# A graph attention block: masked steep scores first, then a fused sum and row minimum, half tiles early, and drain sums on GpSimd

### What does this kernel compute?

```python
def norm_relu(x):                      # over the 128 features
    return maximum(layernorm(x, eps=1e-5), 0)

def gat(h, W, a, adj):                 # one graph layer
    h = h @ W
    s1, s2 = h @ a[:F], h @ a[F:]
    e = leaky_relu(s1[:, :, None] + s2[:, None, :], 0.2)
    e = where(adj > 0, e, -inf)        # -inf, -1e9 or -9e15, by layer
    return softmax(e, axis=-1) @ h

x = x + L0(norm_relu(x), adj)          # attention of 4 heads in 8 key chunks, layer norm
x = x + elu(gat(norm_relu(x), W, a, adj))                       # L1
x = x + gat(norm_relu(x), W, a, adj)                            # L2
h = norm_relu(x)                                                # L3
o = relu(h @ mlp1_w + mlp1_b)                                   # 256 wide
o = elu(elu(gat_without_mask(o, W_fc, a_fc))) + o
o = relu(o @ mlp2_w + mlp2_b)                                   # 128 wide
x = x + relu(elu(elu(gat(o, W_hand, a_hand, adj))) + o)
```

### Which lines change?

With nbias = 0 where there is an edge and very large elsewhere, the first wide pass now makes the steep part y = max(s2, -s1) - nbias without a reduction, and the second makes t = -0.8 (y + s2 / 4) with its row minimum, which is the bias of the exponential directly; the exponential's scale is -1. The two small operations for the shift and two of the columns beside H go. s2 / 4 is a tile of its own: VectorE makes its left half, ScalarE its right half. The left halves of y for tiles 0 and 1 are made ahead of the stage, when half of s2 is there. In the hand layer the order of the s2 parts changes and H of the first pair is made sooner. In the drain the sums of tiles 1, 3 and 5 go to GpSimd, and VectorE's order is new.

```diff
@@ -45,7 +45,7 @@
 EDGES_AT = {0: (2,), 1: (3, 4), 2: (5,), 3: (6,), 4: (7,)}
 W2 = 2 * F
 GATS = 3
-HAND_S2 = ((7, 0, 2), (1, 4, 7), (7, 2, 4), (2, 7, 8))
+HAND_S2 = ((7, 0, 2), (1, 2, 4), (7, 4, 7), (2, 7, 8))
 HAND_H_BANKS = (3, 7, 1, 2)
 EAGER = 5
 LN_EPS = 1e-5
...
@@ -53,12 +53,13 @@
 STEEP = 1.0 - SLOPE
 FAR = 1.0e30
 LOWEST = -3.0e38
+HIGHEST = 3.0e38
 CLIP = 10.0
 LOWEST_WEIGHT = math.exp(-2.0 * CLIP)
 SCORE_SCALE = 1.0 / math.sqrt(D)
 
-S1, MINUS_S1, STEEP_S1 = F, F + 1, F + 2
-FE = F + 3
+MINUS_S1 = F
+FE = F + 1
 
 
 def layout(widths):
...
@@ -309,35 +308,42 @@
         self.scalar_H(act, p)
 
 
-    def vector_max(self, dve, t):
-
+    def scalar_quarter(self, act):
+
+        act.wait_ge(self.s2_made, PAIRS)
+        act.activation(self.m["s2quarter"][:, HALF:N], self.s2row[:, HALF:N], ACT.Copy, scale=0.25).then_inc(self.quarter_made, 1)
+
+    def vector_steep(self, dve, t, cols=slice(0, N)):
+
+        dve.scalar_tensor_tensor(out=self.m["y"][:, t % 2, cols], in0=self.s2row[:, cols],
+                                 scalar=self.H[:, t, MINUS_S1:MINUS_S1 + 1], in1=self.nbias[:, t, cols],
+                                 op0=ALU.max, op1=ALU.subtract).then_inc(self.steep_made, 1)
+
+    def vector_early(self, dve):
+
+        half = slice(0, HALF)
+        dve.wait_ge(self.s2_made, PAIRS // 2)
+        dve.wait_ge(self.H_made, 1)
+        dve.wait_ge(self.w["nbias_made"], NT)
+        self.vector_steep(dve, 0, half)
+        dve.tensor_scalar(self.m["s2quarter"][:, half], self.s2row[:, half], 0.25, None,
+                          ALU.mult).then_inc(self.quarter_made, 1)
+        self.vector_steep(dve, 1, half)
+
+    def vector_scores(self, dve, t):
         if t == 0:
             dve.wait_ge(self.s2_made, PAIRS)
-            dve.wait_ge(self.w["nbias_made"], NT)
         if t >= 2:
             dve.wait_ge(self.t_made, t - 1)
-        dve.tensor_tensor_reduce(self.m["y"][:, t % 2, :], self.s2row[:], self.nbias[:, t, :], 0.25, LOWEST,
-                                 ALU.subtract, ALU.max, self.u[:, t:t + 1]).then_inc(self.y_max, 1)
-
-    def vector_shift(self, dve, t):
-
-        dve.wait_ge(self.y_max, t + 1)
-        dve.wait_ge(self.H_made, t // 2 + 1)
-        one = slice(t, t + 1)
-        dve.scalar_tensor_tensor(out=self.below[:, one], in0=self.u[:, one], scalar=-4.0 * SLOPE,
-                                 in1=self.H[:, t, STEEP_S1:STEEP_S1 + 1], op0=ALU.mult,
-                                 op1=ALU.add).then_inc(self.below_made, 1)
-
-    def vector_scores(self, dve, t):
-        one = slice(t, t + 1)
+            dve.wait_ge(self.H_made, t // 2 + 1)
+        self.vector_steep(dve, t, slice(HALF if t < 2 else 0, N))
+        if t == 0:
+            dve.wait_ge(self.quarter_made, 2)
         if t >= 2:
             dve.wait_ge(self.pr_made, t - 1)
-        dve.scalar_tensor_tensor(out=self.m["t"][:, t % 2, :], in0=self.s2row[:],
-                                 scalar=self.H[:, t, MINUS_S1:MINUS_S1 + 1], in1=self.m["y"][:, t % 2, :],
-                                 op0=ALU.max, op1=ALU.add).then_inc(self.t_made, 1)
-        dve.wait_ge(self.below_made, t + 1)
-        dve.scalar_tensor_tensor(out=self.shift[:, one], in0=self.u[:, one], scalar=-4.0, in1=self.below[:, one],
-                                 op0=ALU.mult, op1=ALU.min).then_inc(self.shift_made, 1)
+        dve.wait_ge(self.steep_made, t + 3)
+        dve.tensor_tensor_reduce(self.m["t"][:, t % 2, :], self.m["y"][:, t % 2, :], self.m["s2quarter"][:], -STEEP, HIGHEST,
+                                 ALU.add, ALU.min, self.minus_max[:, t:t + 1]).then_inc(self.t_made, 1)
 
     def vector_rden(self, dve, t):
         dve.wait_ge(self.pr_made, t + 1)
...
@@ -358,14 +364,30 @@
             dve.wait_ge(self.rest_made, t + 1)
             dve.scalar_tensor_tensor(out=self.x[:, t, :], in0=m["part"][:, t, :], scalar=-1.0, in1=self.x[:, t, :],
                                      op0=ALU.add, op1=ALU.add).then_inc(self.x_out, 1)
+
+    def by_gpsimd(self, t):
+
+        return t % 2 == 1 and t < NT - 1
+
+    def vector_sum(self, dve, t):
+        dve.wait_ge(self.exp2_made, t + 1)
+        dve.wait_ge(self.rest_made, t + 1)
+        dve.tensor_tensor(self.m["part"][:, t, :], self.m["part"][:, t, :], self.m["ev"][:, t, :],
+                          ALU.add).then_inc(self.sum_made, 1)
+
+    def gpsimd_sum(self, pool, t):
+        pool.wait_ge(self.exp2_made, t + 1)
+        pool.wait_ge(self.rest_made, t + 1)
+        pool.tensor_tensor(self.m["part"][:, t, :], self.m["part"][:, t, :], self.m["ev"][:, t, :],
+                           ALU.add).then_inc(self.odd_sum_made, 1)
+
+    def vector_hand_x(self, dve, t):
+        if self.by_gpsimd(t):
+            dve.wait_ge(self.odd_sum_made, t // 2 + 1)
         else:
-            dve.wait_ge(self.exp2_made, t + 1)
-            dve.wait_ge(self.rest_made, t + 1)
-            dve.tensor_tensor(m["part"][:, t, :], m["part"][:, t, :], m["ev"][:, t, :],
-                              ALU.add).then_inc(self.sum_made, 1)
-            dve.wait_ge(self.sum_made, t + 1)
-            dve.scalar_tensor_tensor(out=self.x[:, t, :], in0=m["part"][:, t, :], scalar=0.0, in1=self.x[:, t, :],
-                                     op0=ALU.max, op1=ALU.add).then_inc(self.x_out, 1)
+            dve.wait_ge(self.sum_made, t // 2 + 1 if t < NT - 1 else HALF_TILES + 1)
+        dve.scalar_tensor_tensor(out=self.x[:, t, :], in0=self.m["part"][:, t, :], scalar=0.0, in1=self.x[:, t, :],
+                                 op0=ALU.max, op1=ALU.add).then_inc(self.x_out, 1)
 
     def vector_cut(self, dve, t):
         dve.wait_ge(self.ev_made, t + 1)
...
@@ -373,10 +395,8 @@
 
     def vector_hand(self, dve):
 
-
+        self.vector_early(dve)
         for t in range(NT):
-            self.vector_max(dve, t)
-            self.vector_shift(dve, t)
             self.vector_scores(dve, t)
             if t >= 1:
                 self.vector_rden(dve, t - 1)
...
@@ -384,20 +404,26 @@
             if t == NT - 3:
                 self.vector_rden(dve, NT - 1)
             self.vector_cut(dve, t)
-        for t in range(3):
-            self.vector_finish(dve, t)
-        self.vector_cut(dve, NT - 2)
-        for t in range(3, NT - 1):
-            self.vector_finish(dve, t)
-        self.vector_cut(dve, NT - 1)
-        self.vector_finish(dve, NT - 1)
+        self.vector_sum(dve, 0)
+        self.vector_hand_x(dve, 0)
+        self.vector_sum(dve, 2)
+        self.vector_cut(dve, 6)
+        self.vector_hand_x(dve, 1)
+        self.vector_hand_x(dve, 2)
+        self.vector_sum(dve, 4)
+        self.vector_hand_x(dve, 3)
+        self.vector_hand_x(dve, 4)
+        self.vector_cut(dve, 7)
+        self.vector_hand_x(dve, 5)
+        self.vector_sum(dve, 6)
+        self.vector_hand_x(dve, 6)
+        self.vector_sum(dve, 7)
+        self.vector_hand_x(dve, 7)
 
     def vector(self, dve, before, after):
 
         for t in range(NT + 6):
             if t < NT:
-                self.vector_max(dve, t)
-                self.vector_shift(dve, t)
                 self.vector_scores(dve, t)
             if 1 <= t <= NT:
                 self.vector_rden(dve, t - 1)
...
@@ -469,10 +494,9 @@
     def scalar_exp(self, act, t, turns=1):
         m = self.m
         act.wait_ge(self.t_made, t + 1)
-        act.wait_ge(self.shift_made, t + 1)
         if t >= 3:
             act.wait_ge(self.turn_done, turns * (t - 2))
-        act.activation(m["pr"][:, t % 3, :], m["t"][:, t % 2, :], ACT.Exp, bias=self.shift[:, t:t + 1], scale=STEEP,
+        act.activation(m["pr"][:, t % 3, :], m["t"][:, t % 2, :], ACT.Exp, bias=self.minus_max[:, t:t + 1], scale=-1.0,
                        accum_out=self.den[:, t:t + 1]).then_inc(self.pr_made, 1)
 
     def scalar_evacuate(self, act, t):
...
@@ -572,14 +596,14 @@
 
         if self.kind != "hand":
             pe.wait_ge(self.H_made, PAIRS)
-        for made, count in ((self.t_made, 1),) if self.kind == "hand" else ((self.y_max, 1), (self.t_made, 1)):
+        for made, count in ((self.t_made, 1),) if self.kind == "hand" else ((self.steep_made, 3), (self.t_made, 1)):
             pe.wait_ge(made, count)
             for j in range(WARM):
                 pe.transpose(self.turned(0)[:, 0:P], self.w["ident"], self.w["ident"])
 
     def tensor_fill(self, pe):
 
-        pe.wait_ge(self.y_max, 2)
+        pe.wait_ge(self.steep_made, 4)
         for j in range(WARM):
             pe.transpose(self.turned(1)[:, 0:P], self.w["ident"], self.w["ident"])
 
...
@@ -910,11 +934,13 @@
         self.scalar_o2T(act, 2)
         self.scalar_o2T(act, 3)
         hand.scalar_hand_s2(act, 0)
+        hand.scalar_hand_H(act, 0)
         hand.scalar_hand_s2(act, 1)
         self.scalar_o2T(act, 4)
         hand.scalar_hand_s2(act, 2)
         hand.scalar_hand_s2(act, 3)
-        for p in range(PAIRS):
+        hand.scalar_quarter(act)
+        for p in range(1, PAIRS):
             hand.scalar_hand_H(act, p)
```

(34 more changed lines are left out.)

### Where does the old version spend its time?

One profiled execution on the slowest core, in us unless ns is written; L12 is line 12 of the kernel. 1 busy time (PEld: TensorE's weight loads), 2 busy tenths in 40 slices (PEclk: granted clock), 3 DMA queues, 4 the chain that ended last, 5 costly groups with the idle time before them and its releaser, 6 DMA issues.

```text
span 242.1 us, 4750 instructions; the slowest of 8 cores (241.5 to 242.1 us)
## 1 busy us (share of the span) xinstructions
PE 219.4 (91%) x1706; PEld 168.7 (70%) x1706; DVE 190.3 (79%) x492; ACT 163.4 (67%) x297; POOL 26.1 (11%) x58
## 2 busy tenths in 40 slices
PE   6798999989889898789997799999999999889990
PEld 6543432435354596589995599988888888679990
DVE  2599898999999797699995999970696634599955
ACT  2248999678888566569975588965404324779992
POOL 1510026000001023000031000130000000000050
PEclk9999999999999999999999999999999999999999
DMA  5897354100034300000000000000000000000002
GB/s 130 244 320 265 109 173 133 44 3 0 3 106 145 100 3 0 0 3 0 3 3 1 0 3 0 3 1 0 4 0 0 0 3 0 0 1 3 0 3 87
DMA packets 4759, 11.46 MB, mean 47 GB/s; under 512 B 384, under 2 KB 2432, under 8 KB 4608
## 3 DMA queue, kind: packets, MB, share of 16 engines
q1 hardware_dynamic: 4736, 11.16, 15.2%
HBM read 10.63 MB, written 0.52 MB: 46 GB/s over the span
## 4 chain that ended last, share of the span: by engine, by line
PE 47%; DVE 25%; issue 14%; ACT 9%; DMA 2%; POOL 1%; DVEq 0%; ACTq 0%; POOLq 0%; SPq 0%
PE psum L933 11%; DVE gat_y L319 7%; PE psum L614 6%; PE psum L1258 5%; PE psum L1286 3%; PE psum L1281 3%; PE psum L605 3%; PE psum L766 3%; ACT att_wt L1343 3%; DVE att_wt L1456 2%; DVE ln_stats L118 2%; DMA x<-in_x 2%; PE psum L728 2%; DVE gat_t L335 2%; PE psum L1173 1%
## 5 line engine op out<-in xcount | busy, mean ns | idle before, releaser
L1456 DVE SCALAR_TENSOR_TENSOR att_wt<-att_wt,clip_high 128x1024 f32<-128x1024 f32 x32 | 37.9, 1225 | 2.7 <-ACT att_wt L1343 2.7
L1343 ACT ACTIVATE att_wt<-psum,bounds 128x1024 f32<-128x1024 f32 x32 | 33.9, 1113 | 6.4 <-PE psum L1258 6.4
L933 PE MATMUL psum<-fc_H,clip_high 128*128 128x257 f32 x128 | 29.4, 380 | 0.0
L933 PEld LDWEIGHTS psum<-fc_H,clip_high 128*128 128x128 f32 x128 | 23.7, 190 | 3.2 <-issue 0.2
L319 DVE CUSTOM_DVE_ANT_0 gat_y<-gat_s2row,nbias 128x1024 f32<-128x1024 f32 x16 | 19.3, 1209 | 4.2 <-ACT gat_s2row L300 4.2
L475 ACT ACTIVATE gat_pr<-gat_t,gat_shift 128x1024 f32<-128x1024 f32 x16 | 18.4, 1149 | 5.8 <-DVE gat_shift L339 5.7
L335 DVE SCALAR_TENSOR_TENSOR gat_t<-gat_s2row,gat_H,gat_y 128x1024 f32<-128x1024 f32 x16 | 20.4, 1277 | 0.0
L1258 PE MATMUL psum<-att_qT,att_kT 32*128 32x256 f32 (+1 forms) x192 | 18.3, 480 | 1.8 <-ACT att_wt L1343 1.7
L139 POOL TENSOR_TENSOR ln_rstd<-ln_var_eps,minus_half 128x2 f32<-128x2 f32 (+1 forms) x13 | 10.2, 788 | 83.3 <-DVE ln_var_eps L126 83.3
L567 PE MATMUL psum<-ident,gat_pr 128*128 128x128 f32 x128 | 16.8, 274 | 1.9 <-ACT gat_pr L475 1.9
L879 ACT ACTIVATE fc_ev<-psum,fc_rden 128x256 f32<-128x256 f32 x8 | 3.8, 474 | 20.3 <-DVE fc_rden L827 20.3
(11 more groups left out here) (178 smaller groups left out, 434.7 us busy)
## 6 DMA issues: line engine op xcount, KB each, us to landing
adj<-in_adjT SPq DMA_DIRECT2D x8, 512.0 KB, 7.8
adj<-in_adj SPq DMA_DIRECT2D x8, 512.0 KB, 4.0
later<-in_later SPq DMA_DIRECT2D x1, 1421.5 KB, 14.5
x<-in_x SPq DMA_DIRECT2D x2, 256.0 KB, 3.9
out_x<-x SPq DMA_DIRECT2D x4, 128.0 KB, 1.8
first<-in_first SPq DMA_DIRECT2D x1, 257.0 KB, 4.4
```

The source lines that it names most:

```text
L933: last = pe.matmul(self.acc(t), self.prT[:, j, t * P:(t + 1) * P], self.H[:, j, 2:W2 + 3], start=(j == 0), stop=(j == NT - 1))
L1343: act.activation(self.wt[:, u % WT_RING, 2 * p:2 * p + 2, :], self.scores[:, 2 * p:2 * p + 2, :], ACT.Exp, bias=self.w["minus_clip"][:], s ...
L1456: dve.scalar_tensor_tensor(out=wt, in0=wt, scalar=LOWEST_WEIGHT, in1=high, op0=ALU.max, op1=ALU.min).then_inc(self.wt_made, 1)
```

### How fast was the old version?

| | before |
|---|---|
| time, median of 3 (lowest to highest) | 243.76 us (243.71 to 243.86) |
| the profiled execution: its time | 243.94 us |
| its span, slowest core (all cores) | 242.1 us (241.5 to 242.1) |
| busy: TensorE, VectorE, ScalarE, GpSimd | 91%, 79%, 67%, 11% |
| chain that ended last | PE 47%, DVE 25%, issue 14%, ACT 9%, DMA 2% |
| granted TensorE clock, by core | 0.993 to 0.999 of full speed |
| first graph layer, first wide pass | 99.00 us |
| second graph layer, first wide pass | 132.69 us |
| hand layer, first wide pass | 209.23 us |

### What was expected?

The prediction took TensorE, ScalarE and VectorE as balanced at 2.66 us a tile, so only the beat's start counts. Terms 1.3 + 0.9 + 0.5 + 0.7 = 3.4 us took 243.8 to 240.3 us, range 239.3 to 241.8.

### What happened to the run time?

The edit saved 1.5% of the run time.

| | before | after |
|---|---|---|
| time, median (lowest to highest) | 243.75 us (243.71 to 243.86) | 240.17 us (240.03 to 240.24) |
| ratio to before | | 0.9846, 95% interval 0.9834 to 0.9858 |
| span of the slowest core | 242.1 us | 238.4 us |
| busy: TensorE, VectorE, ScalarE, GpSimd | 91%, 79%, 67%, 11% | 92%, 80%, 69%, 10% |

A forecast was written before the change was run, and what follows sets the result against it.

The forecast's parts named there:

- early half tiles: Start of each masked layer: two half passes and a half copy (about 1.7 us) fit into VectorE's 2.12 us idle.
- First layer: First graph stage: TensorE's beat begins with tile 1's weights, so the whole earlier start counts, 1.3 us.
- Second: Second graph stage: half an evacuation of tile 0 stands ahead of tile 1's exponential, so only tile 0's 0.9 us.
- tile 0's own gain: Start of a stage: tile 0 has its scores about 0.8 us earlier; the second stage's term counts it as 0.9.
- Hand layer: Last stage: ScalarE's copies and a filler stand ahead, so tile 1's transposes come only about 0.5 us earlier.
- the drain: End of kernel: VectorE loses three 0.29 us sums; last cut about 1.2 us earlier, remaining sums give some back: 0.7 us.
- The filler: Last stage: 1.04 us of filler ahead of tile 1's transposes, which therefore come only about 0.5 us earlier.
- The way to slower: Reduction over a just written tile stalls; VectorE's beat 2.66 to about 2.9 us, costing 5 us, about 245 us; slower 0.04.

### Why was the prediction right, and which of its steps were not?

The forecast was 240.3 us, from a gain of 3.4 us (taken from 243.76 us that makes 240.4); measured were 240.17 us and 3.6 us (ratio 0.9846, interval 0.9834 to 0.9858). The kernel is faster mainly because two half passes of VectorE, made while it waited for the second half of s2, let the steady beat begin earlier in each of the three masked layers: 2.0 us by the traces.

**The main cause, early half tiles, held.** The prediction said that the three engines are balanced at 2.66 us a tile, that a shorter steady tile therefore gives nothing, and that only an earlier start of the beat counts. VectorE's tile went from 2.66 to 2.63 us, and TensorE's stayed at 2.66 us from one tile's transposes to the next. With the two early half passes undone and the rest of the change kept, the kernel took 242.79 us, ratio 0.9949, which gives back 2.5 of about 3.7 us. The halves themselves are 2.0 of them (1.06, 0.52 and 0.41 us in the three layers' traces), the rest two delays on VectorE that came in with that kernel, 0.2 us at the end of the first layer and 0.31 in the fc layer. With the fused form alone (no halves, old drain; the s2 quarter and the new product order of the hand layer kept) it took 243.38 us, ratio 0.9979. There the beat still began about 0.22 us earlier in each layer, 0.66 us in all, which the two delays hide in large part. So the traces' sum is 2.0 (halves) + 0.66 (the rest of the change, at the starts) + 0.34 (GpSimd's root, below) + 0.79 (drain) - 0.05 (fc layer) = 3.7 us. The prediction did not price what the form gives at the starts apart from the halves.

**The stages.** First layer: 1.3 us foreseen, 1.62 us found, of which 1.28 us are the start (tile 1's transposes came at 6.69 us after VectorE's first pass inside the layer, now at 5.41 us). Second: 0.9 foreseen, 0.75 found. ScalarE's copy of half of tile 0's transposed weights stands ahead of tile 1's exponential as foreseen. What was too large is tile 0's own gain, put at 0.8 us in one sentence of the prediction and at 0.9 in the sum: its exponential now starts 2.17 us after the first pass in place of 2.79, 0.62 us earlier, and tile 1's 0.74 us earlier. Tile 0's reduction, VectorE's second wide pass, starts 0.90 us after the half pass that it reads (131.01 to 131.91), where an independent operation follows such a half pass after 0.66 us (128.80 to 129.46). Hand layer: 0.5 foreseen, 0.62 found. Tile 0's transposes come no earlier (6.95 us after the fc layer's last g2T, before 6.91), and tile 1's 0.48 us earlier (8.75 and 9.23 us), as the prediction had it; the rest is the next interval, 2.66 us in place of 2.80.

**The missed step: 0.35 us at the end of the first layer.** GpSimd's last reciprocal root started 0.66 us after VectorE's add of epsilon began, now 0.31 us after. This was the same on all eight cores, and it has nothing to do with scores. The change also removed six small operations from GpSimd's setup; with six such operations put back into an unread tile the root started 0.67 us behind again and the layer took 32.43 us in place of 32.07. The prediction put nothing on these operations. They lie off the path and ended 90 us earlier; what matters is that they are there. "Runtime: NRT & Kernel Launch" of the Trainium skill, section on instruction fetch mechanics, says that an engine's instructions are fetched in blocks and that crossing a boundary is "mostly hidden". A boundary that moved by six instructions would fit what was measured; no view here shows the fetch itself, so that much is argued.

**The right size with the wrong reason: the drain.** The prediction put 0.7 us on VectorE losing three sums of 0.29 us to GpSimd, so that the last cut can come 1.2 us earlier, of which the remaining sums give some back. The drain gave 0.79 us in the trace (the cut came 1.17 us earlier behind the first sum, and what follows it takes 1.44 us in place of 1.01), and with the old drain the kernel took 241.1 us. But with the new order and all eight sums on VectorE it took 240.3 us, ratio 0.9845, the same as the changed kernel. The move to GpSimd is worth nothing: GpSimd takes 0.60 us for the first such sum (0.96 us for the other two together) where VectorE takes 0.29, and VectorE then waits for it. "GPSIMD Engine Reference" of the Trainium skill, section 3.1, has a two-input add about twice as long on GpSimd; this trace agrees. What counts is the new order on VectorE. The cut of the last tile no longer queues behind seven finished tiles: it starts 0.34 us after that tile's first exponential ended (234.04 to 234.38), before 1.47 us (237.13 to 238.60). Behind the late cut VectorE also waited 0.47 us for the tile's second exponential, and this wait is gone, which is the larger part of the 0.68 us that the order gave with all sums on VectorE. How the rest splits was not tested.

**The filler**, eight transposes whose result nobody reads, in front of tile 1's transposes in the hand layer was named as the limit there, and in the kernel after they do follow it without a gap. Without it the layer was 0.27 us shorter (24.44 us), not the 0.5 us that I expected before that run: the exponentials, held up by two copies on ScalarE and by VectorE behind them, follow closely.

**The way to slower**, a stall of the reduction over a just written tile, exists but is small. The reduction starts 1.41 us after the pass that it reads, where before an operation that did not read the wide pass ahead of it started after 1.19 us; two narrow operations gone from each tile pay for it.

### What carries over to other kernels?

Where several engines run at the same beat, price a change by when the beat begins and when it ends, not by what it takes off one engine: here a VectorE tile shortened by 0.03 us left TensorE's beat at 2.66 us, and two half passes moved into an idle 2.1 us, in three layers, gave 2.0 us. In a drain, look first at where the last tile's operation stands in the queue; try the new order alone before moving work to a slower engine. Read the traces stretch by stretch between fixed points, as the time of a whole kernel can't resolve 0.3 us; and when a part of a change is taken out, look whether the time came back where that part acts.

### What did the runs show of the hardware that was not expected?

- A start delay of 0.35 us can come and go with a few instructions more or fewer ahead on an engine. On GpSimd this was tested alone: 0.31 or 0.67 us from the add of epsilon to the root, with six operations fewer or more. On VectorE two such delays showed, on all eight cores, in both kernels without the early halves, and neither in the kernel before nor in the changed one. One is at the end of the first layer, where VectorE had run two operations fewer than in the changed kernel: the add of epsilon started 0.76 us after the aggregation (121.06 to 121.82), in the changed kernel 0.41 us (120.01 to 120.42). The other is in the fc layer, where it had run four fewer: the reduction that opens that layer's factors started 0.63 us after ScalarE's copy of the columns began (169.70 to 170.33), in the changed kernel 0.28 us (167.97 to 168.25). These were not tested alone. They are 0.2 and 0.31 of the 2.5 us that the halves seemed to give.
- A VectorE pass that reads the pass just ahead of it, and waits for its semaphore, started 0.1 to 0.2 us later than an independent one. Start to start behind a 128x1024 pass: 1.19 us for an independent operation in the kernel before (100.35 to 101.54), 1.31 us for the reduction of tile 1 with the halves undone, where it has that wait alone (101.51 to 102.82), and 1.41 us in the steady tiles, where a wait for ScalarE stands there too. "VectorE: DVE Perf Modes" of the Trainium skill, section on the DRAIN that can't be avoided, measures that setting a semaphore after each operation of a chain costs nothing extra. Here both kinds of operation set one, and the one that also waits started 0.12 us later (1.31 against 1.19 us); no run tells the wait from the read itself.
